# The 16-bit splits of a vision tower's attention values and second expert layer replaced by 32-bit products

## The edit

The exponential is taken once, to 32 bits, in a ring of four tiles. The values are now the stationary operand, 64 columns each, and two tiles of keys go to the two column halves of the array as 32-bit products of 512 columns. The two halves of the result are added by ScalarE and VectorE; the softmax's denominators are a sum over tiles on GpSimd and then a product with ones; the result is transposed back. In the experts the splits are gone, and the second layer's product is one 32-bit term. The loop over images on TensorE and ScalarE in attention is unrolled.

```diff
-        P32 = later(4 * SEQ, 2 * SEQ).rearrange("p (r n) -> p r n", r=2)
-        Phi, Plo = (later(2 * SEQ * k, 2 * SEQ).bitcast(F16).rearrange("p (r n) -> p r n", r=4) for k in range(2))
+        P32 = later(0, 4 * SEQ).rearrange("p (r n) -> p r n", r=4)
         hid = later(0, 4 * SEQ).rearrange("p (r n) -> p r n", r=4)
         wspread = later(4 * SEQ, 2 * SEQ).rearrange("p (r n) -> p r n", r=2)
...
-        PART_RING, P_RING, SCORE_RING = 4, 2, 2
+        P_RING, SCORE_RING = 4, 2
...
-                    act.wait_ge(hi_used, b * TILES + t + 1)
-                    nc.scalar.activation(Phi[:, t % PART_RING, :], banks(2 * (t % 2), 2), ACT.Exp).then_inc(phi_done, 1)
-
-                    act.wait_ge(plo_done, b * TILES + t + 1)
+                    if t % 2 == 0:
+                        act.wait_ge(p_used, b * (TILES // 2) + t // 2 + 1)
+                    act.wait_ge(p_added, b * TILES + t + 1)
                     nc.scalar.activation(P32[:, t % P_RING, :], banks(2 * (t % 2), 2), ACT.Exp).then_inc(exp_done, 1)
                     if t == 0:
 
-                        act.wait_ge(lo_used, b * TILES + PART_RING)
+                        if b >= 2:
+                            act.wait_ge(den_done, b - 1)
                         for k in range(2):
                             act.wait_ge(side_full[k], side(b, 11, k))
-                            nc.scalar.activation(Pc[:, 512 * k:512 * k + 512], ps[0:1, 6 + k, :], ACT.Exp).then_inc(side_free[k], 1)
-                    if t == 2 and not (isinstance(b, int) and b == 0):
+                            nc.scalar.activation(Pc[b % 2][:, 512 * k:512 * k + 512], ps[0:1, 6 + k, :], ACT.Exp).then_inc(side_free[k], 1)
+                    if t == 1 and not (isinstance(b, int) and b == 0):
+                        attended(b - 1)
+                    if t == 3 and not (isinstance(b, int) and b == 0):
                         square(N2 + b - 1, 128, TILES)
                     if last and 1 <= t <= len(LAST_SIDE):
                         beside(LAST_SIDE[t - 1])
 
+            def attended(b):
+
+                act.wait_ge(class_used, b + 1)
+                nc.scalar.activation(half1[:, :], banks(4, 2)[64:128, :], ACT.Copy).then_inc(half_copied, 1)
+                act.wait_ge(den_done, b + 1)
+                nc.scalar.activation(outT[64:65, :], banks(4, 2)[64:65, :], ACT.Copy).then_inc(den_copied, 1)
...
-                    act.wait_ge(h_lo[x % 2], b * (HT // 2) + x // 2 - 1)
+                    before = x // 2 - 2
+                    act.wait_ge(pair_done if before % 2 else first_done, b * PAIRS + before // 2 + 1)
...
+            def add_halves(b):
+
+                dve.wait_ge(half_copied, b + 1)
+                nc.vector.tensor_tensor(outT[0:D, :], banks(4, 2)[0:D, :], half1[:, :], ALU.add).then_inc(outT_added, 1)
+
             def normalise(b):
 
                 sums = ps[:, 4:6, 0:4 * (D + 1)].rearrange("p a (i d) -> p a i d", d=D + 1)
-                dve.wait_ge(lo_used, (b + 1) * TILES + PART_RING)
+                dve.wait_ge(out_done, b + 1)
...
-            def split(b, x):
-
-                dve.wait_ge(gelu_done, b * HT + x + 1)
-                if not (isinstance(b, int) and b == 0 and x < 8):
-
-                    before = x // 2 - 4
-                    if before % 2 == 0:
-                        dve.wait_ge(first_done, b * PAIRS + before // 2 + 1)
-                    else:
-                        dve.wait_ge(pair_done, b * PAIRS + before // 2 + 1)
-                nc.vector.tensor_copy(high(x), hid[:, x % 4, :]).then_inc(h_hi, 1)
-                if x % 2 == 1:
-                    dve.wait_ge(h_hi, b * HT + x + 1)
-                    nc.vector.tensor_tensor(low(x), hid[:, x % 4, :], high(x), ALU.subtract).then_inc(h_lo[1], 1)
...
-            def low_parts(b, first, last):
-
-                for t in range(first, last):
+            def sum_parts(b, first, last):
+
+                for t in range(max(first, 1), last):
+                    if t == 1:
+
+                        pool.wait_ge(den_done, b)
                     pool.wait_ge(exp_done, b * TILES + t + 1 + SCORE_RING)
-
-                    pool.wait_ge(lo_used, b * TILES + t + 1)
-                    nc.gpsimd.tensor_tensor(Plo[:, t % PART_RING, :], P32[:, t % P_RING, :], Phi[:, t % PART_RING, :],
-                                            ALU.subtract).then_inc(plo_done, 1)
-
-            pool.sem_inc(plo_done, P_RING)
-            low_parts(0, 0, TILES)
-            add_attention(0)
+                    if t == 1:
+                        nc.gpsimd.tensor_tensor(Psum, P32[:, 0, :], P32[:, 1, :], ALU.add).then_inc(p_added, 2)
+                    else:
+                        pool.wait_ge(p_added, b * TILES + t + P_RING)
+                        nc.gpsimd.tensor_tensor(Psum, Psum, P32[:, t % P_RING, :], ALU.add).then_inc(p_added, 1)
+
+            pool.sem_inc(p_added, P_RING)
+            sum_parts(0, 0, TILES)
             with pool.Fori(1, B) as b:
-                low_parts(b, 0, 3)
+                sum_parts(b, 0, 3)
+                add_attention(b - 1)
+                sum_parts(b, 3, 4)
                 rstd(N2 + b - 1, 128, TILES)
-                low_parts(b, 3, TILES)
-                add_attention(b)
-
-
-            def split_low(b, x):
-
-
-                pool.wait_ge(h_hi, b * HT + x + 1)
-                nc.gpsimd.tensor_tensor(low(x), hid[:, x % 4, :], high(x), ALU.subtract).then_inc(h_lo[0], 1)
...
-            def values_high(b, t):
-                pe.wait_ge(phi_done, b * TILES + t + 1)
+            def values(b, t):
+
+                pe.wait_ge(exp_done, b * TILES + t + 2 + SCORE_RING)
                 if t == 0:
 
                     pe.wait_ge(acc_free, b + 1)
-                for i in range(TILES):
-                    for g, VX in enumerate((Vh, Vl)):
-                        last = nc.tensor.matmul(sum_tile(i), Phi[:, t % PART_RING, 128 * i:128 * i + 128], VX[:, bass.ds(b * TILES + t, 1), :],
-                                                start=(t == 0 and i % 4 == 0 and g == 0), stop=False, skip_group_check=True)
-                last.then_inc(hi_used, 1)
-
-            def values_low(b, t):
-                pe.wait_ge(plo_done, b * TILES + t + 1 + P_RING)
-                for i in range(TILES):
-                    last = nc.tensor.matmul(sum_tile(i), Plo[:, t % PART_RING, 128 * i:128 * i + 128], Vh[:, bass.ds(b * TILES + t, 1), :],
-                                            start=False, stop=(t == TILES - 1), skip_group_check=True)
-                last.then_inc(lo_used, 1)
+                for k in range(2):
+                    for h in range(2):
+                        last = nc.tensor.matmul(ps[64 * h:64 * h + 64, 4 + k, :], V32[:, b * TILES + t + h, 0:D],
+                                                P32[:, (t + h) % P_RING, 512 * k:512 * k + 512], start=(t == 0), stop=(t == TILES - 2 and h != k))
+                last.then_inc(p_used, 1)
 
             def class_values(b):
                 for k in range(2):
                     pe.wait_ge(side_free[k], side(b, 11, k))
+                for k in range(2):
+                    last = nc.tensor.matmul(ps[64 * k:64 * k + 64, 4 + k, :], Vc[:, 0:D], Pc[b % 2][:, 512 * k:512 * k + 512], start=False, stop=True)
+                last.then_inc(class_used, 1)
+
+            def denominators(b):
+
+                pe.wait_ge(outT_added, b + 1)
+                pe.wait_ge(p_added, (b + 1) * TILES + P_RING)
+                for k in range(2):
+                    nc.tensor.matmul(ps[64:65, 4 + k, :], ones[:, :], Psum[:, 512 * k:512 * k + 512], start=True, stop=False)
+                    last = nc.tensor.matmul(ps[64:65, 4 + k, :], Vc[:, D:D + 1], Pc[b % 2][:, 512 * k:512 * k + 512], start=False, stop=True)
+                last.then_inc(den_done, 1)
+
+            def token_sums(b):
+
+                pe.wait_ge(den_copied, b + 1)
                 for i in range(TILES):
-                    nc.tensor.matmul(sum_tile(i), Pc[:, 128 * i:128 * i + 128], Vc[:, :],
-                                     start=False, stop=False, skip_group_check=True)
+                    last = nc.tensor.transpose(ps[:, 4 + i // 4, (D + 1) * (i % 4):(D + 1) * (i % 4 + 1)],
+                                               outT[0:D + 1, 128 * i:128 * i + 128], ident32[0:D + 1, 0:D + 1])
+                last.then_inc(out_done, 1)
...
                     turns = TURNS[t] if more else []
-                    for n in turns[0:-1]:
+                    for n in turns:
                         turn(b + 1, n)
-                    values_high(b, t)
-                    for n in turns[-1:]:
-                        turn(b + 1, n)
+                    if t + 2 < TILES:
+                        scores(b, t + 2)
+                    if t == 1 and not (isinstance(b, int) and b == 0):
+                        denominators(b - 1)
+                    if t == 2 and not (isinstance(b, int) and b == 0):
```

(144 more changed lines are left out.)

11 lines of the change are left out of this document (removed).

## The computation

```python
h = tokenise(x)                                   # rfft of patches, then a product with W
h = concatenate([cls_tok, h], axis=1)             # B=4, 1 + 1024 tokens, D=64
# attention on layernorm(h), with a cosine bias on the distance of positions
scores = softmax(Q @ K.T / sqrt(d) + bias)        # 1025 x 1025 for each image
h = h + scores @ V
# experts on xf = layernorm(h): E=8, H=256, top 2
for e in range(E):
    g = gelu(xf @ W1[e] + b1[e])
    out = out + w_dense[:, e:e + 1] * (g @ W2[e] + b2[e])
h = h + out
```

## Baseline

| what | value |
|---|---|
| median of 3 runs | 431.12 us (429.21 to 439.48) |
| span of the profiled execution | 426.8 us |
| busy, share of the span | PE 77%, VectorE 75%, GpSimd 46%, ScalarE 45% |
| 160 to 195 us (attention) | of 35 us: PE 30.7, VectorE 20.2, ScalarE 23.0, GpSimd 24.0; clock 1.00 |
| 330 to 365 us (experts) | of 35 us: PE 29.5, VectorE 33.8, ScalarE 16.7, GpSimd 21.4; clock 0.90 |

### One profiled run, no edit

One profiled execution on the slowest core, in us unless ns is written; L12 is line 12 of the kernel. 1 busy time (PEld: TensorE's weight loads), 2 busy tenths in 40 slices (PEclk: granted clock), 3 DMA queues, 4 the chain that ended last, 5 costly groups with the idle time before them and its releaser, 6 DMA issues.

```text
span 426.8 us, 7024 instructions
## 1 busy us (share of the span) xinstructions
PE 329.9 (77%) x2575; PEld 185.0 (43%) x2575; DVE 318.6 (75%) x380; ACT 193.0 (45%) x214; POOL 194.6 (46%) x96
## 2 busy tenths in 40 slices
PE   3789999395998799797784946778966797659745
PEld 3364665351366365465661422344422443235313
DVE  3523655879862864937669896889999999997993
ACT  1022243041676476667636454254655255524610
POOL 0001101100385596769552644265566646663660
PEclk9979999655799899999989896599999899988986
DMA  8999790000000000000000000000000000001001
GB/s 179 213 214 214 145 172 3 0 0 0 2 2 2 0 1 0 0 0 2 3 2 0 0 2 1 0 2 2 25 2 0 0 25 0 0 0 26 0 0 26
DMA packets 19752, 13.48 MB, mean 32 GB/s; under 512 B 9781, under 2 KB 19318, under 8 KB 19732
## 3 DMA queue, kind: packets, MB, share of 16 engines
q1 hardware_dynamic: 19132, 12.89, 15.3%
q10 hardware_dynamic: 600, 0.31, 0.4%
HBM read 12.14 MB, written 1.05 MB: 31 GB/s over the span
## 4 chain that ended last, share of the span: by engine, by line
issue 34%; DVE 24%; PE 24%; POOL 12%; DMA 2%; ACT 2%; ACTq 1%; POOLq 0%; DVEq 0%
PE ps L1195 5%; PE ps L1379 5%; DVE KB L803 5%; POOL xs L1006 4%; POOL QB L1001 4%; DVE mpart L715 3%; PE ps L1360 3%; DVE KA L800 3%; POOL xs L984 3%; PE ps L1396 2%; DMA qcol<-negmask_dram 2%; DVE mpart L690 2%; DVE xs L906 2%; DVE QA L800 2%; PE ps L1209 2%
## 5 line engine op out<-in xcount | busy, mean ns | idle before, releaser
L1001 POOL TENSOR_TENSOR QB<-xs,QA 128x1024 f16<-128x1024 f32 x32 | 74.6, 2331 | 79.3 <-DVE QA L800 79.3
L538 ACT ACTIVATE xs<-ps,b_sb 128x1024 f32<-128x1024 f32 x64 | 69.0, 1110 | 69.7 <-PE ps L1360 52.6
L803 DVE TENSOR_TENSOR KB<-xs,KA 128x1024 f16<-128x1024 f32 x32 | 92.2, 2880 | 1.1
L984 POOL TENSOR_TENSOR xs<-xs 128x1024 f16<-128x1024 f32 x32 | 69.6, 2192 | 44.5 <-ACT xs L470 42.0
L1379 PE MATMUL ps<-QA,parts 128*64 128x512 f16 x128 | 42.9, 420 | 24.5 <-DVE KB L803 15.0
L961 POOL TENSOR_TENSOR stats<-stats,minus_half 128x8 f32<-128x8 f32 (+2 forms) x9 | 14.3, 1592 | 79.1 <-DVE stats L611 79.0
L467 ACT ACTIVATE xs<-ps 128x1024 f16<-128x1024 f32 x32 | 32.5, 1017 | 24.9 <-PE ps L1195 24.2
L1379 PE MATMUL ps<-KA,parts 128*64 128x512 f16 x128 | 43.2, 422 | 0.0
L1360 PE MATMUL ps<-FA,WA 128*128 (+1 forms) x128 | 42.4, 416 | 1.0 <-ACT xs L538 1.0
L1360 PE MATMUL ps<-FA,WB 128*128 (+1 forms) x128 | 41.0, 404 | 0.0
L1051 PE MATMUL ps<-xs,G 128*128 (+2 forms) x96 | 35.4, 521 | 2.8 <-SPq L365 1.7
(11 more groups left out here) (197 smaller groups left out, 654.2 us busy)
## 6 DMA issues: line engine op xcount, KB each, us to landing
xs<-x_dram SPq DMA_DIRECT2D x6, 1024.0 KB, 13.5
xs<-x_dram SPq DMA_DIRECT2D x4, 512.0 KB, 11.5
w1f<-w_dram SPq DMA_DIRECT2D x2, 512.0 KB, 6.1
out_dram<-h_tok SPq DMA_DIRECT2D x3, 256.0 KB
wf_sb<-wf_dram SPq DMA_DIRECT2D x1, 630.0 KB
xs<-x_dram SPq DMA_DIRECT2D x8, 64.0 KB, 13.0
KA<-ktab_dram SPq DMA_DIRECT2D x4, 128.0 KB, 2.9
w_sb<-w_dram SPq DMA_DIRECT2D x1, 512.0 KB, 8.3
```

The lines of the kernel that those rows point to most:

```text
L538: nc.scalar.activation(hid[:, x % 4, :], banks(2 * (x % 2), 2), ACT.Gelu, bias=b1_sb[:, n:n + 1], scale=1.0 / WSCALE).then_inc(gelu_done, 1)
L803: nc.vector.tensor_tensor(low(x), hid[:, x % 4, :], high(x), ALU.subtract).then_inc(h_lo[1], 1)
L984: nc.gpsimd.tensor_tensor(Plo[:, t % PART_RING, :], P32[:, t % P_RING, :], Phi[:, t % PART_RING, :], ALU.subtract).then_inc(plo_done, 1)
L1001: nc.gpsimd.tensor_tensor(low(x), hid[:, x % 4, :], high(x), ALU.subtract).then_inc(h_lo[0], 1)
```

## Timing with the edit

Run time went up by 14.8%.

The changed kernel takes 495.47 us (median of 4 runs, 493.99 to 496.0) against 432.45 us of the kernel before on the same chips: a ratio of 1.148, 95% interval 1.1398 to 1.1563. Some runs of the kernel before fall into a slower state, so the ratios here use its fast runs alone, and of its 13 runs beside the first four experiments only the five fast ones, 427.81 to 433.9 us, are compared with. The profiled execution spans 494.2 us against 426.8.

The account below looks back on a forecast made before the run. The prediction took VectorE to bound the experts before, then the loop through four hidden tiles, and a loop around GpSimd's additions in attention: 431 - 20 (experts) - 4 (attention), about 407 us; range 391 to 427.

Parts of the forecast that it names:

- the price of a 32-bit product: On TensorE: one 32-bit product of 512 columns costs about 0.43 us, from four taking 1.98 us with the tail.
- The loop through the ring: Experts: a GELU waits until second-layer products two steps back have read its slot; 4.65 us a step against 5.45 before.
- the two column halves run side by side: Experts' second layer: if both halves start together in 32 bits as in 16, it takes 0.86 us a step.
- Its rival, halves one after the other: Experts: 32-bit halves run in sequence at a lower clock, 5.8 us a step, kernel 446 us; slower given 0.07.
- side work, folding and the ends: Experts: these give back part of the 26 us saved over 32 steps, leaving a gain of 20 us.
- a loop around them of about 25 us: Attention: GpSimd's seven additions, residual addition and norm take 22.4 us an image; denominators close the loop, against 28.3 before.
- The tail that the prediction put at 5 us: Attention, last image: exposed halves, denominators and transposes, about 5 us, against fewer class-token products.

Follow-up runs that it names:

- the first four experiments: Against the changed kernel: experts' parts taken back, 474.33 us; new products in 16 bits, 435.96; eight hidden tiles, 429.15; denominators' products cut to 8 columns, 476.88.

## Review

### Why the prediction was wrong

The prediction was 407 us, faster, with 20 us gained in the experts and 4 in attention. The measured time is 495.47 us: 67 us more in the trace, 46 of them in attention and 21 in the experts.

**The main cause.** A product of 512 columns in 32 bits takes TensorE 0.86 us, four times the 0.215 us of a 16-bit one. With all of the new products in 16 bits, in the same order and with the ring of four hidden tiles, the kernel took 435.96 us, 59.5 us less; the experts were 35.5 us shorter and attention 22.8. In the experts nothing covers the long products: the ring of four lets a GELU start only when the second-layer products ahead of it are done. The four products take 1.9 us and TensorE is then idle for 1.2 to 1.4 us behind the first GELU, 5.37 us a step, so all that VectorE was relieved of is lost again. With a ring of eight and nothing else changed the kernel took 429.15 us, 66 less, its steps 3.92 us, and it was level with the kernel before (427.81 to 433.9 us beside it). Attention is the larger part of the loss, 46 of 67 us, and stays at 164 us with the ring of eight: half of it is the length of the products, the other half stays open.

**The step that failed: the price of a 32-bit product.** The prediction took four records of the 32-bit projection, 1.98 us, for four products and priced one at 0.43 us. Each 32-bit product shows as two records. The projection issues two products an image and eight in all, and its group counts 16 of this shape; the second layer issues 128 and its group counts 256, while in 16 bits four products left four records. The duration was read rightly and its count was not held against the source. The Trainium skill, page "FP8 and Floating Point Precision", section "TensorE Precision Notes", says that true FP32 takes four passes through the array; an estimate by that rule is four times the 0.215 us of a 16-bit product, 0.86 us, and the trace agrees (1.89 us for four products in two column halves, 0.62 us in 16 bits).

The price is not the whole of the miss. The predicted 0.43 us lies a third of the way from 0.215 to 0.86, so an estimate of the kernel at that price is 435.96 and a third of 59.5, about 456 us, still 49 more than predicted. By the same third the experts would take about 202 us, 17 more than the prediction gave them, and attention about 147, some 34 more. These rests are the fold and the new order in attention, below.

**The loop through the ring: mechanism right, one term mis-sized.** The prediction summed second layer 0.86, two GELUs 2.22, one first-layer tile 0.86, spreading 0.22 and latencies 0.5 to 4.65 us. Measured: second layer 1.9, two GELUs 2.1, one first-layer tile 0.9, spreading 0.2 and gaps of 0.3, together 5.4 us. Only the second layer was far off. That the two column halves run side by side, which the prediction made its condition, held for 32 bits too: eight records of 0.43 us lie in 1.89 us. Its rival, halves one after the other, did not happen.

**The fold: a term too small.** The prediction gave side work, folding and the ends 6 us in all. The fold, in which the expert sums of an image go back to its tokens, takes 7.0 us an image beyond the steps: TensorE waits 3.21 us for the last GELU and the copied weights, and the following 7 us ran at a granted clock of 0.51. With the ring of eight it takes 2.5 us. In the kernel before it hid beside VectorE.

**Attention: a gain forecast where TensorE's path grew.** The prediction bounded an image by GpSimd's seven additions and a loop around them of about 25 us, and forecast 4 us gained. GpSimd was no limit: its additions took 2.38 us each, and it stood idle for 26.9 us over two images, waiting for the denominators' products. TensorE lay on the path, for when those products were cut to 8 columns their length came off one for one. The second and third image take 37.8 and 37.2 us instead of 28.3 and 27.2, and the fourth with its tail 62.5 instead of 36.0; the first, which has no sums of an earlier image to finish, takes 25.2 instead of 25.5. With the denominators' products cut attention was 16.5 us shorter, with all of the new products in 16 bits 22.8 us. The tail that the prediction put at 5 us is 13.4 us, from the last class products at 254.7 to 268.1 us, 7.2 of it the denominators at the lower clock.

**What stays open.** With every new product in 16 bits attention is still 22.9 us longer than before. Moving ScalarE's copy of the denominators gave 2.4 us, where runs of the same attention code differ by 1.6. The rest may lie in the order of the last image's side work, in the serial tail (halves, sum, denominators, copy, transposes, normalising) and in stretches at the lower clock; no run told these apart. The mean granted clock of the 16-bit kernel was 0.84, where it was 0.88 in the changed kernel and 0.89 in the kernel before, so part of the 22.9 us may be the clock's.

### To carry over

Count the records of a group against the instructions that the source issues before taking a price from it; a 32-bit product is two records, and here it cost four 16-bit ones. A split or a cast between two stages is also a buffer: taking it away ties the producer's slot to the consumer behind it, so when it goes the ring has to grow (four to eight tiles was worth 66 us of 495). Products that stand alone in a serial tail are paid at full length, and here at the lower clock.

### What the runs showed beyond that

GpSimd's addition of 128x1024 in 32 bits in the experts stage took 2.78 us in the kernel before, beside a VectorE busy 33.8 of 35 us, and 2.35 us in the changed kernel, where VectorE is busy 5.15 of 43 us (357 to 400 us). The Trainium skill, page "GPSIMD Engine Reference", section "1. Specifications", says that GpSimd's SBUF interfaces are shared with VectorE, with contention from VectorE instructions in a two-port mode or with two SBUF inputs. The two numbers agree with that, and no run here isolates it.

The lower clock cost the changed kernel the fold of each image: TensorE had been idle for 3.21 us ahead of it, the stretch from 352.4 to 359.4 us was granted 0.51, and the same fold and first-layer products took 7.6 us from 351.8 to 359.4, where with the ring of eight, at a granted clock of 1.00 and with no gap ahead, they took 4.3 us (324.5 to 328.8).
